# Two layers of attention and experts: paired PSUM banks replaced by any two single banks, and products of ones at the start

### What is the reference?

```python
x = x + attention_0(layernorm(x))     # 16 query heads, 4 key/value heads, causal softmax
x = x + experts_0(layernorm(x))       # top 1 of 8: y = (silu(a) * g) @ w2[e], times its softmax probability
x = x + attention_1(layernorm(x))     # latent k/v of 32 features with layernorm, rotary q and k, causal softmax
x = x + experts_1(layernorm(x))       # top 2 of 8: y = relu(x @ w1[e] + b1[e]) @ w2[e] + b2[e], gated

# attention, per sequence and head, s = 512
att = where(causal, q @ k.T / sqrt(8), -inf)
ctx = softmax(att) @ v
return ctx_of_all_heads @ wo
```

### What does the change do?

Maxima, scores and the first products of layer 0's experts now take any two free banks of the six, not a fixed pair; those of layer 1's experts take any one. Each of the two banks has its own semaphore counts: TensorE tells when each is full, VectorE or ScalarE reads each with an instruction of its own (up to 128 x 512), and each read gives its bank back. The scheduler's model gives the first bank back after half of the assumed duration; the assumed durations themselves are not changed. At the beginning VectorE sets a tile of ones before it waits for the constants, and TensorE multiplies it by itself 90 times (128 x 128, bf16) into bank 0, whose contents no one reads. The timetable's numbers are others too.

```diff
@@ -71,26 +71,28 @@
 MAX_UNITS = sum(-(-HALF_PAIRS // (QT // (t + 1))) for t in range(QT))
 
 FILL_SLOTS = 8
-REST_LOADS, REST_AT = 15, 6.5
+REST_LOADS = 15
+REST_AT = 6.5
 X_LOADS = (5.5, 6.0, 55.0, 56.0, 90.0, 91.0)
 FILLS = ((75.0, 80.0, 85.0, 90.0, 95.0, 100.0), (300.0, 310.0, 320.0, 330.0, 340.0, 350.0, 360.0, 370.0, 380.0, 390.0))
 FIRST_PREP = 8.0
-FIRST_SCORES = 65.51
+FIRST_SCORES = 42.33
 AHEAD = (92.93, 87.27)
-LAG = 3.0
-LENGTHS = (40.0, 37.5, 37.4, 35.8, 45.3, 45.3, 45.24, 41.35, 44.0, 44.0, 44.0, 45.86, 34.5, 37.66, 38.0, 37.51)
-GAP = 0.29
-HURRY = ((30.0, 30.0), (-4.49, 32.6))
-SCATTER = ((1.8, 1.1), (2.08, 2.55))
-EXPERTS_AFTER = ((5.44, 8.92), (12.95, 21.95))
-SLOT = ((2.47, 2.51), (2.97, 1.57))
-COMBINE = ((3.2, 2.0), (1.91, 0.2))
+LAG = 2.89
+LENGTHS = (37.8, 35.3, 33.39, 33.6, 45.3, 45.3, 45.24, 41.35, 41.5, 41.5, 48.33, 43.4, 34.5, 37.17, 38.0, 37.51)
+GAP = -0.08
+HURRY = ((30.0, 30.0), (-14.81, 17.63))
+SCATTER = ((0.96, 1.1), (2.08, 2.55))
+EXPERTS_AFTER = ((5.44, 4.92), (7.04, 14.15))
+SLOT = ((2.47, 2.51), (2.97, 1.49))
+COMBINE = ((2.3, 2.44), (2.9, 0.77))
 W1_COLS = (2 * FFN, FFN + FCH + DIM)
 W1_RING = (4, 6)
 OUT_GROUP = 2
+WARM_UP = 90
 
 KEPT = 32
-W1_AHEAD = 5.15
+W1_AHEAD = -0.56
 SEND_LAG = (70.0, 5.0)
 
 TAKE_BEHIND = 28
...
@@ -325,8 +326,15 @@
 
 RING_OF = {kind: "misc" for kind in ("turn", "q0", "kv0", "lat", "rotate", "lat_turn", "v1", "m_hi", "normalise", "values", "turn_ctx",
                                      "project", "logits", "places", "turn_rows", "second")}
-RING_OF.update({kind: "pairs" for kind in ("max", "score", "first")})
-RINGS = {"misc": (6, 7), "pairs": (0, 2, 4)}
+RING_OF.update({kind: "units" for kind in ("max", "score", "first")})
+RINGS = {"misc": (6, 7), "units": (0, 1, 2, 3, 4, 5)}
+
+
+def banks_of(s):
+
+    return 2 if s.kind in ("max", "score") or (s.kind == "first" and s.layer == 0) else 1
+
+
 NOT_BEFORE = ("load_x", "load_rest", "fill", "load_expert")
 XT_KINDS = ("turn", "turn_ctx")
 HAND_OVER = 0.2
...
@@ -609,8 +617,8 @@
             if s.kind == "stats" and engine == "dve" and len(self.users["small"]) >= 2:
                 old = self.users["small"][-2]
                 at = max(at, self.of("norm", old.layer, old.b, old.x).done.get("act", LATE))
-            if engine == "pe" and s.kind in RING_OF and not (s.kind == "values" and s.y) and not (s.kind == "first" and s.layer and s.x % 2):
-                at = max(at, min(bank_free[bank] for bank in RINGS[RING_OF[s.kind]]) + HAND_OVER)
+            if engine == "pe" and s.kind in RING_OF and not (s.kind == "values" and s.y):
+                at = max(at, sorted(bank_free[bank] for bank in RINGS[RING_OF[s.kind]])[banks_of(s) - 1] + HAND_OVER)
             return at
 
         left = sum(len(self.parts(s)) for s in self.steps)
...
@@ -658,19 +666,16 @@
         if engine == "pe":
             if s.kind == "values" and s.y:
                 s.uses = self.of("values", s.layer, s.b, s.x, 0).uses
-            elif s.kind == "first" and s.layer and s.x % 2:
-                s.uses = [(self.of("first", 1, s.b, s.x - 1).uses[0][0] + 1, 1)]
             else:
-                bank = min(ring, key=lambda k: bank_free[k])
-                bank_free[bank] = LATE
-                if s.kind == "first":
-                    s.uses = [(bank + k, 1) for k in range(2 - s.layer)]
-                else:
-                    s.uses = [(bank, 2 if ring[1] - ring[0] == 2 else 1)]
+                s.uses = sorted(ring, key=lambda k: bank_free[k])[0:banks_of(s)]
+                for bank in s.uses:
+                    bank_free[bank] = LATE
             return
-        if engine == [e for e, _ in self.parts(s) if e in ("act", "dve")][-1] and (s.kind != "first" or s.layer == 0 or s.x % 2 or s.x == SLOTS[1] - 1):
-            bank = s.uses[0][0]
-            bank_free[bank - bank % 2 if RING_OF[s.kind] == "pairs" else bank] = at
+        last, us = [(e, us) for e, us in self.parts(s) if e in ("act", "dve")][-1]
+        if engine == last:
+
+            bank_free[s.uses[0]] = at - us / 2 if banks_of(s) > 1 else at
+            bank_free[s.uses[-1]] = at
 
     def fill_banks(self):
         self.read_out, self.told, self.inside = [0] * 8, [0] * 8, [None] * 8
...
@@ -678,16 +683,15 @@
             if s.kind == "values" and s.y:
                 s.uses = self.of("values", s.layer, s.b, s.x, 0).uses
             else:
-                s.uses = [self.fill(bank, s.kind != "values", banks) for bank, banks in s.uses]
-
-    def fill(self, bank, told, banks):
+                s.uses = [self.fill(bank, s.kind != "values") for bank in s.uses]
+
+    def fill(self, bank, told):
         self.read_out[bank] += 1
         self.told[bank] += told
         use = Use(bank, [], self.read_out[bank], self.told[bank])
-        for i in range(bank, bank + banks):
-            if self.inside[i] and (self.inside[i].bank, self.inside[i].after) not in use.needs:
-                use.needs.append((self.inside[i].bank, self.inside[i].after))
-            self.inside[i] = use
+        if self.inside[bank]:
+            use.needs.append((bank, self.inside[bank].after))
+        self.inside[bank] = use
         return use
 
     def order(self, engine):
...
@@ -1004,7 +1008,7 @@
                     for name in "kq":
                         sp.wait_ge(parked[name, i], parks_done(Step("park", s.layer, s.b, name)))
                     if stack_turn(s) > 1:
-                        u = scores_of_earlier(s).uses[0]
+                        u = scores_of_earlier(s).uses[-1]
                         sp.wait_ge(full[u.bank], u.filled)
                     for k in range(2):
                         if s.layer == 0:
...
@@ -1151,7 +1155,7 @@
 
                 elif s.kind == "score":
 
-                    u = s.uses[0]
+                    u = s.uses[-1]
                     pool.wait_ge(read[u.bank], u.after)
                     units, stride, offs = MASKS[s.y]
                     first = 2 * SEQ * (s.slot - units + 1)
...
@@ -1195,8 +1199,12 @@
                 for n, value in u.needs:
                     pe.wait_ge(read[n], value)
 
+
+            pe.wait_ge(constants_made, 1)
+            for _ in range(WARM_UP):
+                pe.matmul(bank[0][:, 0:P], ones_bf[:, :], ones_bf[:, :])
             pe.wait_ge(consts_loaded, 2 * DMA)
-            pe.wait_ge(constants_made, 1)
+            pe.wait_ge(constants_made, 2)
             reg = {}
             for s in plan.order("pe"):
                 layer, b, i = s.layer, s.b, stack_of(s)
...
@@ -1266,8 +1274,9 @@
                         pe.wait_ge(rows_set[i], 4 * DMA)
                         for name in "qk":
                             pe.wait_ge(stacked[name, i, f], stacks_done(name, batch_of(s)))
-                    room(u)
-                    both = [(bank[u.bank + k], slice(64 * k, 64 * k + 64), slice(64 * k, 64 * k + MASKROWS)) for k in range(2)]
+                    for v in s.uses:
+                        room(v)
+                    both = [(bank[s.uses[k].bank], slice(64 * k, 64 * k + 64), slice(64 * k, 64 * k + MASKROWS)) for k in range(2)]
                     for j in range(n):
                         pair = f * HALF_PAIRS + p0 + j
                         end = (j + 1) * width
...
@@ -1276,12 +1285,13 @@
                                       start=True, stop=False)
                         for out, half, _ in both:
                             pe.matmul(out[:, end - P:end - P // 2], ident_up[half, :], mask[half, :], start=False, stop=False)
-                        for out, half, _ in both:
+                        for v, (out, half, _) in zip(s.uses, both):
                             ins = pe.matmul(out[:, end - P // 2:end], ident_low[half, :], mask[half, :], start=False, stop=True)
-                    ins.then_inc(full[u.bank], 1)
+                            if j == n - 1:
+                                ins.then_inc(full[v.bank], 1)
 
                 elif s.kind == "m_hi":
-                    v = of("max", layer, b, s.x, (QT - 1, HALF_PAIRS - 1)).uses[0]
+                    v = of("max", layer, b, s.x, (QT - 1, HALF_PAIRS - 1)).uses[-1]
                     pe.wait_ge(read[v.bank], v.after)
                     room(u)
                     pe.transpose(bank[u.bank][0:HALF_HEADS * QT, 0:P], neg_max[s.x][:, :, :].rearrange("p h t -> p (h t)"),
...
@@ -1291,14 +1301,16 @@
                     quad = s.x
                     if s.y == 0:
                         pe.wait_ge(stacked["m", i, quad // 2], 2 * DMA * stack_turn(s))
-                    room(u)
+                    for v in s.uses:
+                        room(v)
                     for n, (x, j, off) in enumerate(UNITS[s.y]):
                         pair = 2 * quad + x
                         for k in range(2):
                             rows = slice(64 * k, 64 * k + MAXROWS)
```

(21 more changed lines are left out.)

### What did one profiled run look like?

How to read it: one execution, slowest core, us unless ns; L and a number is a source line. 1 busy time by engine, 2 the same in 40 slices (tenths; PEclk the granted TensorE clock), 3 DMA queues, 4 the chain that set the end, 5 groups by cost and what they waited for, 6 DMA issues and landing times.

```text
span 1157.2 us, 26679 instructions
## 1 busy us (share of the span) xinstructions
PE 959.7 (83%) x9732; PEld 632.9 (55%) x9732; DVE 684.0 (59%) x1480; ACT 617.0 (53%) x1148; POOL 479.7 (41%) x646
## 2 busy tenths in 40 slices
PE   4888899848999888956999899987779985788871
PEld 2534445416877444523977544543345685777771
DVE  2878788737547787747546878897756141011125
ACT  4176777712544586623444567774557762344540
POOL 3043433360111774453111576455753436515541
PEclk9769999957999798867999879996889997799996
DMA  6535232253665334442744214424321354556665
GB/s 153 137 108 150 75 96 68 64 159 91 206 202 144 101 102 111 86 157 64 229 148 128 53 50 112 113 76 125 103 60 33 97 152 126 158 158 192 188 187 174
DMA packets 142874, 142.86 MB, mean 123 GB/s; under 512 B 35036, under 2 KB 121116, under 8 KB 142588
## 3 DMA queue, kind: packets, MB, share of 16 engines
q1 hardware_dynamic: 136156, 127.61, 40.2%
q0 software_dynamic: 6592, 13.55, 3.5%
HBM read 100.31 MB, written 45.95 MB: 126 GB/s over the span
## 4 chain that ended last, share of the span: by engine, by line
PE 56%; DVE 13%; ACT 10%; another core or an unknown queue 9%; issue 6%; DMA 3%; POOL 2%; SPq 1%; DVEq 0%; ACTq 0%; POOLq 0%
PE psum L1317 12%; PE psum L1385 12%; PE psum L1395 8%; DVE neg_max L1561 8%; PE psum L1299 5%; ACT scratch L1507 5%; PE psum L1275 5%; PE psum L1245 2%; PE psum L1327 2%; ACT hidden_t L1543 2%; DVE X L1588 1%; PE psum L1352 1%; PE psum L1209 1%; PE psum L1280 1%
## 5 line engine op out<-in xcount | busy, mean ns | idle before, releaser
L1561 DVE TENSOR_REDUCE neg_max<-psum 128x2 f32<-128x768 f32 (+3 forms) x352 | 384.4, 1122 | 117.2 <-PE psum L1280 78.6
L1507 ACT ACTIVATE scratch<-psum 128x1024 f32<-128x1024 f32 x320 | 319.0, 1024 | 119.4 <-PE psum L1299 100.4
L1160 POOL TENSOR_SCALAR_AFFINE_SELECT scratch<-scratch 128x512 f32<-128x512 f32 x256 | 159.0, 638 | 344.4 <-ACT scratch L1507 342.4
L1385 PE MATMUL psum<-rows_t,w_now 128*128 128x128 f32 x1360 | 183.1, 287 | 13.5 <-issue 5.9
L1317 PE MATMUL psum<-scratch,values 128*32 128x512 f32 (+3 forms) x2048 | 186.3, 490 | 5.4 <-POOL scratch L1160 2.1
L1275 PE MATMUL psum<-k_stack,q_stack 52*128 52x128 bf16 (+3 forms) x1024 | 152.9, 334 | 43.3 <-DVE neg_max L1561 22.8
L1385 PEld LDWEIGHTS psum<-rows_t,w_now 128*128 128x128 f32 x1360 | 169.3, 200 | 21.3 <-issue 14.3
L1395 PE MATMUL psum<-w,hidden_t 128*128 x992 | 143.6, 291 | 30.5 <-ACT hidden_t L1543 11.9
L1299 PE MATMUL psum<-q_stack,k_stack 55*128 55x512 bf16 (+3 forms) x1024 | 130.1, 322 | 32.0 <-ACT scratch L1507 13.7
L1395 PEld LDWEIGHTS psum<-w,hidden_t 128*128 128x128 f32 x992 | 126.4, 200 | 43.9 <-issue 43.1
L1543 ACT ACTIVATE hidden_t<-psum,w_now 128x128 f32<-128x128 f32 x312 | 88.0, 372 | 107.0 <-remote 48.3
(11 more groups left out here) (122 smaller groups left out, 1072.3 us busy)
## 6 DMA issues: line engine op xcount, KB each, us to landing
w_now<-in_w SPq DMA_DIRECT2D x78, 322.0 KB
w_now<-in_w SPq DMA_DIRECT2D x46, 512.0 KB
q_stack<-q_parts SPq DMA_DIRECT2D x64, 192.0 KB
q_parts<-q_parts SPq DMA_DIRECT2D x16, 384.0 KB, 3.5
k_stack<-k_parts SPq DMA_DIRECT2D x32, 192.0 KB
rows_in<-sorted_in SPq DMA_DIRECT2D x18, 258.0 KB
sorted_in<-in_empty_rows SPq DMA_DIRECT2D x8, 516.0 KB
q_parts<-q_parts SPq DMA_DIRECT2D x16, 256.0 KB, 3.4
```

Source lines behind the costliest of these rows:

```text
L1160: pool.affine_select(out=diag, in_=diag, compare_op=ALU.is_ge, fill=0.0, base=0, pattern=[[0, 4], [1, P]], channel_multiplier=-1).then_inc ...
L1385: ins = pe.matmul(bank[v.bank][:, c * P:(c + 1) * P], w1_now[layer][w.slot][:, n * FFN + c * P:n * FFN + (c + 1) * P], rows)
L1507: act.activation(expd[s.slot], psum[:, u.bank:u.bank + 2, :], ACT.Exp, scale=SCALE).then_inc(read[u.bank], 1)
L1561: return dve.tensor_reduce(out=out, in_=in_, axis=AX, op=op, negate=negate)
```

### How fast was the old version?

| | |
|---|---|
| time, median of 3 executions | 1159.9 us (1155.35 to 1161.0) |
| the profiled execution: own time, span | 1158.88 us, 1157.2 us |
| TensorE products, busy | 959.7 us, 83% of the span |
| TensorE weight loads, busy (overlap the products) | 632.9 us, 55% |
| VectorE busy | 684.0 us, 59% |
| ScalarE busy | 617.0 us, 53% |
| GpSimd busy | 479.7 us, 41% |
| granted TensorE clock, mean | 0.883 |

### What was expected?

Attention was taken as bound by TensorE, VectorE and ScalarE, close to their limits together. Second reads 22, banks -36 and start -7 summed to -21 us, about 1139 us, range 1112 to 1167.

### Faster or slower?

Run time went up by 1.7%.

The changed kernel takes 1181.3 us (median of 10 executions, 1176.2 to 1185.2) against 1160.5 us for the kernel before beside it: ratio 1.0174, 95% interval 1.0142 to 1.0206. It is slower by 1.7%, where a gain of 21 us was forecast. The ratios leave disturbed executions out, so they are not always the quotient of the medians told beside them.

The account below looks back on a forecast made before the run.

Parts of the forecast that it names:

- 36 us to come back from banks given back earlier: At TensorE's maxima and scores: banks returned after half a read, any two banks, return about half its idle time, 36 us.
- The cost of the second reads: Reads of bank pairs on ScalarE and VectorE become two: about 54 and 53 us more, 12 + 10 us on the chain.
- the sum of 22 us: Time added by the second reads on the chain of waits, exponentials and reductions together: some 12 + 10 = 22 us.
- ScalarE's share: Split exponentials on ScalarE: 320 x 0.17 = about 54 us more; part of the 12 + 10 us on the chain.
- an earlier start of the first scores: At the start, around 50 to 55 us: spreads VectorE's load, estimated to gain 7 us.
- a shorter plan behind the choice of experts: Behind the choice of experts: the shorter plan may return a few more us; not in the sum.
- The products of ones: At the start on TensorE: clock granted in full there anyway, 1.00 from 5 to 10 us, so nothing counted.
- The way to the other side: Attention: VectorE some 7 us busier, three engines block each other, 16 batches lose about 2 us each: 1178 us; slower 0.18.

### Why was the prediction wrong?

**The main cause.** VectorE's reductions to maxima were one instruction for two banks and became two. With this part alone, the order of the work and the banks left as they were, the kernel took 1176.9 us against 1161.9, ratio 1.0144 (1.0101 to 1.0187); the whole change has 1.0174 (1.0142 to 1.0206). The split added 22.1 us of VectorE's busy time, and in the profiled executions VectorE's idle time hardly fell (473.2 to 470.5 us) while the span grew by 19.4 us; TensorE's busy time stayed at 959.7 us, and its products waited for reductions for 41.4 us instead of 31.5.

**The step that failed: 36 us to come back from banks given back earlier.** The prediction took TensorE's 75 us of idle time before the products of maxima and scores for want of banks, and expected half of it back from returning each bank after its half of the read and from taking any two free banks. Nothing came back. With only the reads split, in the old order and with the old pairs given back at the end, the ratio to the kernel before was 1.0152 (1.0108 to 1.0195); with single banks given back by their own reads, any two banks and the new order it was 1.0169 (1.0112 to 1.0226) without the products of ones and 1.0174 with them. In the changed kernel the waits for a bank that VectorE or ScalarE still read took 64.7 us of TensorE's time, against 62.4 before, and all idle time before these products 90.4 us against 75.3. One reason stands in the diff: TensorE waits for both of its banks before the first product for maxima or scores, so a bank that comes back early is of use only if another is free as well. The rest is a reading of these runs, not a measurement of its own: such waits say that the reader is behind, and its second instruction puts it further behind. The Trainium skill, Perfetto Trace Analysis, Optimizing Scalar/DVE Operations, names the hope of the change: where ScalarE and VectorE aren't saturated but cause gaps elsewhere, smaller instructions may let work complete sooner. Here the runs show no such gain.

**The cost of the second reads: wrong in size, and worth more than its place on the chain.** The prediction took 0.15 to 0.17 us a unit from the durations, 107 us of additional busy time in all, and priced 22 us of it by the share of the chain of waits. Measured, reductions cost 22.1 us / 352 = 63 ns a unit and exponentials 21.4 us / 320 = 67 ns: the second read starts before the first has ended. By those prices and the 83 and 57 reads that the prediction put on the chain, the loss would have been 9 us; it was 15 us by the medians and 17 by the ratio (1.0144 of 1160) from the reductions alone. So two errors partly cancelled, and that the sum of 22 us came near the loss was luck. The share of one chain undercounted VectorE here, whose delay grew by about 1 us in each of the 16 passes of attention.

**ScalarE's share.** The prediction gave the split exponentials 10 of those 22 us. On top of the split reductions they cost nothing that can be measured: the kernel with both splits had the ratio 1.0152, the one with the reductions alone 1.0144, and ScalarE took its additional 17.1 us out of its idle time. What they cost by themselves isn't known.

**The start and the shorter plan.** The prediction estimated 7 us from an earlier start of the first scores, and hoped for a few more from a shorter plan behind the choice of experts. The first exponential starts at 61.0 us before and at 61.1 us after. With the new timetable numbers alone it started at 59.0 us, and the kernel took 1168.9 us against 1164.3, ratio 1.0034 (0.9999 to 1.0070): no gain from either.

**The products of ones: nothing counted, and nothing came, but the reason was wrong.** Without them the changed kernel took 1184.7 us, ratio 1.0169 against 1.0174. The prediction read the clock column, 1.00, as full speed from the start. The products' durations say otherwise: in the kernel before, four transposes take 1.09 us at 10.9 us, as they do in the changed kernel at 25.7 us where the column shows 0.50; once the products of ones have run they take 0.63 us. So at the start TensorE runs at the lower level, 1.2 GHz. The Trainium skill, TensorE: Matmul & The Clock Gate, Part 1, has 1.2 GHz as the default of an idle array; by that the trace agrees. The first two sequences were prepared sooner, and this was lost at once, in a wait of 6.87 us after the second, where ScalarE had waited for a DMA.

**The way to the other side.** The prediction named it: VectorE 7 us busier from 110 to 190 us, three engines blocking each other, 2 us lost in each of 16 passes, 1178 us. The time is close to the 1181 us measured, in part by luck: 16 times 2 us is 32 us, not the 18 that 1178 stands above 1160. What the runs bear out is a loss in every pass through VectorE, of about 1 us. From 110 to 190 us VectorE was busy for 68.9 us with the reductions split and for 65.8 in the changed kernel, against 66.5 before, and not for the 73 that were forecast. That ScalarE blocks too isn't seen. Nor is it shown that the scheduler's too short read durations (0.88 to 1.15 us for a reduction) do harm. It plans the changed kernel's end 5.5 us earlier than that of the kernel before; a plan with longer reads was not run.

**What stays open.** With the old timetable numbers the changed kernel took 1221.0 us, ratio 1.0485, where the same split reads in fixed pairs and the old order had 1.0148: any two banks and the order made for them cost 3.3% as long as the old numbers stood, and almost nothing with the new ones (1.0174). The order is at fault, since the numbers, which set nothing but the order and which bank each step takes, take the loss away; it shows in VectorE's idle time before reductions, 146.0 us with the old numbers and 107.4 with the new. Which step of it is not known. The 0.3% between the split reductions (1.0144) and the whole change (1.0174) lies within the intervals. The changed kernel's VectorE is busy for 29.3 us more than before, of which the reductions hold 21.5; the rest is not explained.

### To carry to other kernels

Before buffers are made finer, look at what the reader of the buffer does when it is late: if its added busy time can't be taken out of its own idle time, each instruction more goes into the span, even on an engine that is busy for 59%. The busy share does not tell which engine that is: VectorE (59%) passed its 22 us on, ScalarE (53%) took up its 17. A run with the reads of one engine split does. Price a second instruction by the increase of busy time, start to start, not by the profile's duration of one, and try a change of mechanism in the unchanged order before the order is made anew for it.

### What did the runs show of the hardware?

Two instructions back to back overlap on ScalarE and VectorE: 640 exponentials of 605 ns each would take 387 us, and ScalarE was busy with them for 340.4 us. The cost of splitting one read of two PSUM banks was 63 to 67 ns on ScalarE and 61 to 63 ns on VectorE. The Trainium skill, Perfetto Trace Analysis, Optimizing Scalar/DVE Operations, says the same of the overlap: the profiled latency is about twice the engine's own overhead, since the half for the write's acknowledgement overlaps the next instruction. Its figures for PSUM are about 51 ns for ScalarE, which is near, and about 125 ns for VectorE, which is twice what was measured here; here the measurement decides.

The clock column can mislead at the start of a trace: it showed 1.00 for TensorE up to 40 us in the kernel before, while four transposes took 1.09 us there, as long as at a shown 0.50 in the changed kernel, against 0.63 us at 2.4 GHz, after the products of ones. The duration of a known product tells more.
